# Moving the column accumulator of a normalised adjacency product from GpSimd to VectorE

**Trace summary.** How to read it: one execution, slowest core, us unless ns; L and a number is a source line. 1 busy time by engine, 2 the same in 40 slices (tenths; PEclk the granted TensorE clock), 3 DMA queues, 4 the chain that set the end, 5 groups by cost and what they waited for, 6 DMA issues and landing times.

```text
span 112.1 us, 1204 instructions; the slowest of 8 cores (109.0 to 112.1 us)
## 1 busy us (share of the span) xinstructions
PE 72.0 (64%) x348; PEld 58.3 (52%) x348; DVE 72.0 (64%) x132; ACT 54.4 (49%) x135; POOL 64.7 (58%) x71
## 2 busy tenths in 40 slices
PE   0003381399882692592699677879999999998000
PEld 0001270298661681481387556647678888897000
DVE  0014644848835665598797979789788842079980
ACT  4002056255650492805462543725766432688980
POOL 7000535918765457580988797977999940007770
PEclk9999999999999589959656999999999999999755
DMA  2979999999999999933998659999810000000045
GB/s 60 257 190 295 309 334 274 355 337 238 277 288 304 322 303 318 330 125 91 303 415 259 250 136 308 304 280 273 316 53 0 0 0 0 0 6 0 0 187 187
DMA packets 6054, 23.21 MB, mean 207 GB/s; under 512 B 672, under 2 KB 1312, under 8 KB 4896
## 3 DMA queue, kind: packets, MB, share of 16 engines
q1 hardware_dynamic: 6048, 23.14, 66.6%
HBM read 22.09 MB, written 1.05 MB: 206 GB/s over the span
## 4 chain that ended last, share of the span: by engine, by line
POOL 29%; PE 14%; issue 8%; DVE 8%; ACT 1%; POOLq 1%; DVEq 0%
POOL V L310 13%; PE psum L587 13%; POOL d L258 8%; POOL V L304 4%; DVE stats L524 2%; POOL diag_degree L272 2%; DVE far_sum L521 2%; POOL rstd L318 2%; DVE mean_var L528 1%; ACT far_sum L397 1%; PE psum L626 1%; POOLq L78 1%; PE psum L580 1%; DVE xl L429 1%; DVE S_lo L423 1%
## 5 line engine op out<-in xcount | busy, mean ns | idle before, releaser
L587 PE MATMUL psum<-S_hi,xh 128*128 128x512 f32 (+1 forms) x80 | 32.4, 405 | 7.8 <-DVE xl L429 7.4
L587 PE MATMUL psum<-S_lo,xh 128*128 128x512 f32 (+1 forms) x80 | 30.0, 376 | 0.0
L587 PE MATMUL psum<-S_hi,xl 128*128 128x512 f32 (+1 forms) x80 | 29.9, 374 | 0.0
L258 POOL TENSOR_TENSOR d<-degree,mhalf 128x1 f32<-128x1 f32 x16 | 16.1, 1003 | 20.5 <-DVE degree L474 9.5
L429 DVE SCALAR_TENSOR_TENSOR xl<-X,d,xh 128x512 fp32r<-128x512 f32 x16 | 21.9, 1366 | 6.0 <-ACT xh L336 6.0
L587 PEld LDWEIGHTS psum<-S_hi,xh 128*128 128x128 f32 x80 | 16.8, 211 | 11.3 <-DVE xl L429 9.2
L336 ACT ACTIVATE xh<-X,d 128x512 fp32r<-128x512 f32 x16 | 11.5, 721 | 17.0 <-issue 13.3
L557 PE MATMUL psum<-ident,far_sum 128*128 128x128 f32 x48 | 10.5, 379 | 11.5 <-DVE far_sum L451 11.5
L587 PEld LDWEIGHTS psum<-S_hi,xl 128*128 128x128 f32 x80 | 16.5, 207 | 2.5
L587 PEld LDWEIGHTS psum<-S_lo,xh 128*128 128x128 f32 x80 | 16.7, 209 | 1.9
L310 POOL TENSOR_TENSOR V<-V,shells 128x1280 f32<-128x1280 f32 (+9 forms) x10 | 17.5, 1752 | 0.0
(11 more groups left out here) (44 smaller groups left out, 82.8 us busy)
## 6 DMA issues: line engine op xcount, KB each, us to landing
shells<-in_adj SPq DMA_DIRECT2D x5, 1536.0 KB, 12.1
X<-in_x SPq DMA_DIRECT2D x16, 256.0 KB, 9.5
shells<-in_adj SPq DMA_DIRECT2D x1, 1408.0 KB, 18.0
shells<-in_adj SPq DMA_DIRECT2D x1, 1280.0 KB, 13.8
shells<-in_adj SPq DMA_DIRECT2D x1, 1152.0 KB, 7.1
shells<-in_adj SPq DMA_DIRECT2D x2, 512.0 KB, 7.5
shells<-in_adj SPq DMA_DIRECT2D x1, 1024.0 KB, 9.5
shells<-in_adj SPq DMA_DIRECT2D x1, 896.0 KB, 5.3
```

What stands on the lines that cost most here:

```text
L258: pool.tensor_tensor(d[:, k:k + 1], degree[:, k:k + 1], mhalf[:, 0:1], ALU.pow).then_inc(d_ready, 1)
L587: last = pe.matmul(Y[u], xs[:, m % XRING, b * F:(b + 1) * F], S[:, m, t0 * P:t1 * P], start=(m == 0 and i == 0), stop=(m == T - 1 and i == 2))
```

**Starting point.**

| what | before |
|---|---|
| device time, median of 3 runs | 114.17 us (113.57 to 114.18) |
| span of the profiled execution, slowest core (7) | 112.1 us |
| spans of the 8 cores | 109.0 to 112.1 us |
| busy: TensorE, VectorE, ScalarE, GpSimd | 72.0, 72.0, 54.4, 64.7 us |
| V additions on GpSimd, all but the next column (L310) | 2.91 us at 1280 columns (47.14 to 50.05 us), 2.38 at 1024, 1.28 at 512 |
| V addition on GpSimd, next column (L304) | 0.46 us alone, 0.54 between 59 and 80 us |
| starts of the degrees 5 to 11 (L484) | 53.13, 58.80, 64.07, 68.93, 73.38, 77.42, 81.06 us |
| TensorE, 81.5 to 97.5 us | 15.90 of 16.00 us busy, granted clock 1.00 |
| TensorE's granted clock, 53.5 to 59 and 59 to 64 us | 0.54, 0.82 |
| transfers, 28 slices to 81 us | 9 tenths busy and more in most, 250 to 330 GB/s in most |
| products of one shell (L587) at a clock of 1.00 | about 2.9 us |

**Reference program.**

```python
# x: (8, 2048, 128), A: (2048, 2048), W: (128, 128), all float32
HW = einsum('bnf,fo->bno', x, W)
A_norm = relu((A + A.T) * 0.5)
D = sum(A_norm, axis=1)
d = where(D > 0, D ** -0.5, 0)
L = eye(N) - d[:, None] * A_norm * d[None, :]
y = relu(einsum('nm,bmo->bno', L, HW))
out = layernorm(x + y, axis=-1)      # no weights, eps 1e-5
```

**Change tried.** GpSimd no longer touches V. VectorE adds all tiles of V right of the diagonal in one addition, behind the degree of the same shell (from shell 12 on behind xl too), and one semaphore v_ready takes the place of v_next_ready and v_ready. GpSimd keeps the power (inverse_root) in these shells.

```diff
@@ gpsimd, for k in range(T)
                 if k >= OWN:
-                    if k < LATE - 1:
-                        inverse_root(k)
-                    if k < T - 1:
-
-                        pool.wait_ge(relu_done, k - OWN + 1)
-                        if k > OWN:
-                            pool.wait_ge(v_ready, k - OWN)
-                        pool.tensor_tensor(V[:, cols(k + 1 - V0)], V[:, cols(k + 1 - V0)],
-                                           tiles(k, k, k + 1, False), ALU.add).then_inc(v_next_ready, 1)
-                    if k >= LATE - 1:
-                        inverse_root(k)
-                    if k < T - 2:
-                        beyond = V[:, (k + 2 - V0) * P:]
-                        pool.tensor_tensor(beyond, beyond, tiles(k, k, k + 2, False, T - k - 2), ALU.add)\
-                            .then_inc(v_ready, 1)
+                    inverse_root(k)
@@ vector
+            def column_adds(k):
+
+                if k < T - 1:
+                    dve.wait_ge(relu_done, k - OWN + 1)
+                    if k > OWN:
+                        dve.wait_ge(v_ready, k - OWN)
+                    beyond = V[:, (k + 1 - V0) * P:]
+                    dve.tensor_tensor(beyond, beyond, tiles(k, k, k + 1, False, T - k - 1), ALU.add)\
+                       .then_inc(v_ready, 1)
@@ vector, for k in range(T)
                     else:
                         degree_sum(k)
                         x_lo(k - 1)
+                    column_adds(k)
             x_lo(T - 1)
@@ tensor, column_sums
-                pe.wait_ge(v_next_ready, k - OWN)
+                pe.wait_ge(v_ready, k - OWN)
```

More of the change, by code:

```diff
@@ L173, in gnn_resnorm @@
         d_neg_ready = sem("d_neg_ready")
-        v_next_ready = sem("v_next_ready")
         v_ready = sem("v_ready")
```

**Forecast.** Bound up to about 81 us by a loop of VectorE and GpSimd, TensorE full for 16 us behind it. First step 2.3 us plus six steps 27.9 to 21.8, together 8.4, less 1.5, leaves 7: 107.2 us, range 104.8 to 110.5.

**After the run.** Change in run time: -5.4%.

The kernel after the change takes 107.45 us (median of 4 runs, 106.95 to 107.59) against 113.87 us before (4 runs on the same chip): a ratio of 0.946, 95% interval 0.940 to 0.952. The profiled execution took 107.58 us, its slowest core (5) 105.8 us, the eight cores 102.4 to 105.8 us. Ratios leave out the executions in which one half of the chip was slower than the other, so they can differ a little from the quotient of two medians.

What follows compares the result with a forecast made beforehand.

Steps and rivals of the forecast that it cites:

- The first step: Before the six steps: held 1408-column row addition (4.18 us) and V's addition become about 1.5 us each, saving some 2.3 us.
- The six further steps: Loop steps from 53.13 to 81.06 us: claimed to fall from 27.9 to about 21.8 us as VectorE's own work.
- One step of 9 tiles: One degree to the next, V over 9 tiles on VectorE: claimed about 4.0 us where it took 5.27.
- the chain beside VectorE: Within a loop step: d, xh and relu (0.4 + 0.1 + 0.65 + 1.3 us) claimed to fit beside VectorE's work.
- d gets in between two additions of VectorE: In each loop step: GpSimd's power d gets in behind V's addition, not waiting for the row addition after it; 0.4 us.
- the losing case: Loop: d waits for both VectorE additions each step, 5.5 us a step against 5.27, about 115.5 us; slower given 0.04.
- The deduction of 1.5 us: Taken off the 8.4 us gain: transfers follow only nearly until 81 us; TensorE's clock 0.54 to 0.82, 53 to 64 us.

**Why the prediction was right, and which terms were mis-sized.**

Forecast: 107.2 us, 7 us faster than the 114.17 us known then. Measured: 107.45 us, 6.4 us faster than the 113.87 us of the four runs before.

**The main cause.** Before the change each shell's large V addition on GpSimd (2.38 us at 1024 columns) kept VectorE's next instruction with two operands in SBUF from finishing: xl took 2.57 us instead of 0.75, and the next degree stood right behind it. With the addition on VectorE (about 1.3 us in its place) the seven steps from degree 4 to degree 11 fell from 35.17 to 27.73 us. That it is the hold was shown directly: the changed kernel with additions of the same sizes put back on GpSimd, on a buffer that nobody reads, took 114.79 us (one run), 1.019 of the kernel before, with S_lo, VectorE's other such instruction, at 2.38 us instead of 0.68 and the seven steps at 36.4 to 37.4 us on all eight cores. With only the small next-column addition moved and the large one left on GpSimd the time was 0.994 of before, where the whole change gives 0.946.

The Trainium skill, in "SBUF — State Buffer", section "SBUF: two separate sides", says that VectorE and GpSimd share one pair of ports as an exclusive lock, which whoever starts first has for the whole instruction; it counts VectorE's instructions with two inputs in SBUF among those that need it when GpSimd's reads SBUF. The traces agree: the held xl before the change and the held S_lo with the additions put back ended 0.54 to 0.56 us behind the end of GpSimd's addition, for additions of 1.26 to 3.31 us.

**The first step, 2.3 us: right.** The forecast was that the row addition of 1408 columns, held to 4.18 us by GpSimd, and V's addition would take some 1.5 us each in turn. Degree 4 to 5 fell from 7.24 to 4.88 us, by 2.36, on the two profiled slowest cores. On the others this step took 6.08 to 7.25 us before and 4.88 to 5.94 after: the shell landed at another time there, and before the change it was S_lo or xl that GpSimd held on some of them and not the row addition.

**The six further steps, 27.9 to 21.8 us: right in kind, 1.0 us too hopeful.** They took 22.85 us. One step of 9 tiles was forecast at 4.0 us and took 4.20. The term that was mis-sized is the chain beside VectorE: d, xh and relu behind V's addition were put at 2.45 us, with room beside VectorE's own work, and took 2.56 us in the step from 6 to 7 (57.80 to 60.36) and 2.81 in the one before it (52.93 to 55.74). Most of the miss is in one step, degree 5 to 6, at 4.99 us. On the profiled core VectorE stood idle for 0.65 us before that degree. ScalarE's timeline there:

```profile
53.44 0.73 ACT L321 ACTIVATE xh<-X,d 128x512 fp32r<-128x512 f32 x1 [1.66 <-POOL d L257]
54.37 1.27 ACT L364 ACTIVATE shells<-shells 128x1280 f32<-128x1280 f32 x1 [0.21 <-DVE shells L449]
55.55 0.19 ACT L364 ACTIVATION_READ_ACCUMULATOR shells<-shells 128x1 f32 x1
```

The relu waits for VectorE's row addition, not for xh, and its row sum is there at 55.74 us, 0.14 us behind the end of xl (55.60). The sum took d, xh and relu as one chain beside VectorE and left out that the relu also starts behind the row addition. In the step from 6 to 7 it is the same on a smaller scale: the row sum is there at 60.36 us, 0.03 us behind xl, and the degree starts at 60.45. Between degrees 5 and 6 this explains 0.14 to 0.2 us; the degree starts only at 56.25 us, and for the other 0.4 to 0.5 us no run here has a cause. It is there on every core, and it is shorter (0.22 us idle in all) with V's addition split in two.

**d gets in between two additions of VectorE: right.** It was read from a GpSimd addition that ran between two adjacent VectorE additions early in the kernel. After the change d ends 0.4 us behind V's addition in the traced step. This was what separated 107 us from the losing case, in which d waits for both of VectorE's additions. The price of that case, 115.5 us, does not follow from its terms: 2.3 us saved and six steps longer by 0.23 us leave it near 113.3 us, and no row gives the other 2 us that it puts down to TensorE's clock.

**The deduction of 1.5 us: its size came out near by luck, its reasons did not hold on the slowest core.** It was put down to transfers that follow only nearly and to TensorE at a low clock. On the profiled core no row addition after degree 4 waited for a transfer (on four of the other cores one did, for 0.26 to 0.96 us), and TensorE's granted clock was 1.00 from 53.5 to 64 us, where it had been 0.54 and 0.82 before. What took its place is the 1.0 us in the steps above and 0.65 us behind degree 11: from its start to the end of the span are 31.04 us before and 31.69 us after. There TensorE needs V's next column before it goes on with its products. Before the change GpSimd added that column ahead of the power, from shell 11 on; now it is the whole of V's addition and stands behind the degree. TensorE waited 0.24 us for it before and waits 0.72 us now, the first line on core 7 before and the second on core 5 after:

```profile
81.60 0.35 PE L580 MATMUL psum<-ones,V 128*128 128x1 f32 x2 [0.24 <-POOL V L304]
...
75.13 0.35 PE L576 MATMUL psum<-ones,V 128*128 128x1 f32 x2 [0.72 <-DVE V L479]
```

That is 0.48 of the 0.65 us. Adding the next column first, on VectorE, shortened this wait to 0.28 us but did not give the time back: from degree 11 to the end took 32.0 to 32.2 us then, because the power behind degree 11 took 2.20 us instead of 0.93 and a later column came 0.64 us late.

The account of the two profiled cores closes: 2.36 + 5.08 gained, 0.65 lost behind degree 11 and 0.49 because the slowest core came to degree 4 later, together 6.3 us, the difference of the spans (112.1 to 105.8 us).

**The transfers were nearer to the limit than the trace of the slowest core shows.** With each place in the ring given back some 2.6 us later, the changed kernel took 0.973 of before instead of 0.946: two row additions waited 1.25 and 1.97 us for their shell on the slowest core, and about as long on three others. So the forecast was right to look at the transfers; what it did not have is that the change also gives the places back earlier, and that the faster loop leans on it.

**What to carry to other kernels.**

An addition on GpSimd is not free work for an idle engine when VectorE has instructions with two operands in SBUF: look for a VectorE instruction that takes longer than its own shape elsewhere in the same trace, and for a GpSimd instruction that ends about half a microsecond before it. If that instruction stands in a loop that carries a dependence, work out the step with both additions on VectorE, one behind the other; here 2.4 us of hold were exchanged for 1.3 us of work. Then check what the faster loop asks of the transfers, on all cores.

**What the runs showed that I had not expected.**

**GpSimd does not always get in when VectorE ends an instruction.** With the next column alone on VectorE, d took 0.55 us in every second step and 1.53 to 2.40 us in the others. GpSimd, core 3:

```profile
50.80 0.55 POOL L259 TENSOR_TENSOR d<-degree,mhalf 128x1 f32<-128x1 f32 x1 [3.44 <-DVE degree L481]
...
56.32 2.40 POOL L259 TENSOR_TENSOR d<-degree,mhalf 128x1 f32<-128x1 f32 x1 [1.49 <-DVE degree L481]
```

The second d ends at 58.72 us: it missed the end of the short V addition (56.45), was not let in at the end of the row addition (57.71) either, and ended 0.4 us behind S_lo (58.31). With V's whole addition on VectorE, but split in two, the same showed behind degree 11: 2.20 us. In the changed kernel d waited for one long addition each time up to degree 11 and always came next, with the same times on all eight cores. What decides between the two engines where both are waiting, these runs do not settle.

**The transfers of neighbouring cores were served unequally.** In the run with late places, moved GB/s in 40 slices of the span, core 0 (102.6 us, no late shell) and core 1 (107.8 us):

```profile
GB/s 77 329 259 226 296 381 299 309 284 311 368 276 349 314 312 322 354 252 57 332 414 379 272 225 302 269 303 356 342 71 0 0 0 0 6 0 0 42 162 205
...
GB/s 59 266 229 277 271 354 319 301 319 267 290 257 324 332 351 328 341 208 22 191 265 270 340 253 341 327 327 346 373 67 0 0 0 0 6 0 0 8 187 195
```

Behind the gap core 0, which asked 1.9 us earlier, got 332, 414 and 379 GB/s, core 1 only 191, 265 and 270. In each of the four executions of this kernel one core of each pair (0 and 1, 2 and 3, 4 and 5, 6 and 7) took 2.3 to 5.9 us longer than its neighbour, and it was not always the same one. That the two of a pair take from one supply fits this but was not tested.
